# A two-layer graph attention kernel: running sums stored and crossing rows gathered, and half of a weighing given to ScalarE

### What is the reference?

```python
h = jnp.maximum(_layernorm(x), 0.0)
# twice: W1 without, W2 with the residual
feat = (h @ W).reshape(N, H, D)                      # 4 heads of 64
e = leaky_relu(sum(feat * al)[src] + sum(feat * ar)[dst], 0.2)
a = softmax of e over the edges of each dst
rst = segment_sum(feat[src] * a[:, :, None], dst)    # + h in layer 2
h = elu(rst)
x = x + h
# then the message network over the edges and the update network over the nodes
```

### Which lines change?

Both layers store every pair of running sums to DRAM (R1, R2). After the loop GpSimd gathers the one row per partition that has to be mended, and this row stands in for `cap`, whose two updates per step go. `add_even` now waits until the store of three steps ago has landed, since the ring is reused. In layer 2 ScalarE weighs every second tile, with four activations of 64 columns. The copy of x into Xfull stays in 98 pieces.

```diff
@@ -68,6 +68,8 @@
     by_src = dram("by_src", [EDGES + 1, ROW], I32)
     end_of = dram("end_of", [P * NODE_TILES, 1], I32)
     H1 = dram("H1", [EDGES, D], F32)
+    R1 = dram("R1", [EDGES, D], F32)
+    R2 = dram("R2", [EDGES, D], F32)
     F2 = dram("F2", [EDGES + 1, FROW], F32)
     Xfull = dram("Xfull", [N_NODES, D], F32)
     GS = dram("GS", [EDGES, HIDDEN], F32)
@@ -687,7 +689,6 @@
             xring = t_("xring", [P, FR, 2, D])
             val = t_("val", [P, 2, 2, D])
             acc = t_("acc", [P, 3, 2, D])
-            cap = t_("cap", [P, D])
             ex = t_("ex", [P, 2, 2, D])
             h1 = t_("h1", [P, FR, 2, D])
             early = high[:, :, :].rearrange("p t f -> p (t f)")
@@ -704,6 +705,7 @@
             fix_er = t_("fix_er", [P, HEADS])
             f2fix_own = fix_er[:, :]
             rfix = t_("rfix", [P, D])
+            rgot = t_("rgot", [P, 2, D])
             hfix = t_("hfix", [P, D])
             xfix = t_("xfix", [P, D])
             ofix = t_("ofix", [P, D])
@@ -746,11 +748,17 @@
             x_in = [sm(f"x_in{s}") for s in range(FR)]
             x_out = [sm(f"x_out{s}") for s in range(FR)]
             (w_in, w_hi, w_lo) = ([sm(f"{n}{s}") for s in range(2)] for n in ("w_in", "w_hi", "w_lo"))
+            rgot_zero, rgot_in = sm("rgot_zero"), sm("rgot_in")
+            a_ready, odd_made = sm("a_ready"), sm("odd_made")
+            r_out = [sm(f"r_out{s}") for s in range(3)]
+            q_out = [sm(f"q_out{s}") for s in range(3)]
             r2_ready, f2_even, mw1e_in, mw1e_hi, hi_made, lo_made, fix_low = (sm(n) for n in (
                 "r2_ready", "f2_even", "mw1e_in", "mw1e_hi", "hi_made", "lo_made", "fix_low"))
 
             sorted_rows = by_dst.rearrange("(p t) w -> p t w", t=TILES)
             h1_rows = H1.rearrange("(p t) w -> p t w", t=TILES)
+            r_rows = R1.rearrange("(p t) w -> p t w", t=TILES)
+            q_rows = R2.rearrange("(p t) w -> p t w", t=TILES)
             f2_rows = F2[0:EDGES, :].rearrange("(p t) w -> p t w", t=TILES)
             w_dram = {"mw1": mW1[0:2 * D, :], "mw2": mW2, "uw1": uW1, "uw2": uW2}
 
@@ -787,11 +795,19 @@
                         sp.wait_ge(h1_made, G_ + 1)
                         sp.dma_start(h1_rows[:, 2 * G_:2 * G_ + 2, :], pair(h1, G_)).then_inc(h_out[G_ % FR], 16)
 
+                    def store_r(G_):
+                        sp.wait_ge(acc_made, G_ + 1)
+                        sp.dma_start(r_rows[:, 2 * G_:2 * G_ + 2, :], acc[:, G_ % 3, :, :]).then_inc(r_out[G_ % 3], 16)
+
+                    def store_q(G_):
+                        sp.wait_ge(acc2_made, G_ + 1)
+                        sp.dma_start(q_rows[:, 2 * G_:2 * G_ + 2, :], acc[:, G_ % 3, :, :]).then_inc(q_out[G_ % 3], 16)
+
                     def store_f2(G_):
                         sp.wait_ge(f2_made, G_ + 1)
                         sp.dma_start(f2_rows[:, 2 * G_:2 * G_ + 2, :], f2[:, G_ % FR, :, 0:FROW]).then_inc(g_out[G_ % FR], 16)
 
-                    staged(PAIRS, (store_f2, 12), (store_h, 6), (load_f, 0))
+                    staged(PAIRS, (store_f2, 12), (store_h, 6), (store_r, 4), (load_f, 0))
 
                     def load_hx(G_):
                         if G_ >= FR:
@@ -809,7 +825,11 @@
                         sp.dma_start(stages[n % 2].rearrange("p (k n) -> p k n", k=per),
                                      w_dram[name][k0 * P:(k0 + per) * P, :].rearrange("(k p) n -> p k n", p=P)).then_inc(w_in[n % 2], 16)
 
-                    for G_ in range(PAIRS):
+                    for G_ in range(PAIRS + 2):
+                        if G_ >= 2:
+                            store_q(G_ - 2)
+                        if G_ >= PAIRS:
+                            continue
                         load_hx(G_)
                         if G_ >= FREE_AT and (G_ - FREE_AT) % PER_CHUNK == 0 and (G_ - FREE_AT) // PER_CHUNK < len(chunks):
                             load_weights((G_ - FREE_AT) // PER_CHUNK)
@@ -836,6 +856,17 @@
                     pool.indirect_dma_start(out=xfix[:, :], out_offset=None, in_=x,
                                             in_offset=bass.IndirectOffsetOnAxis(ap=dst0_i[:, 0:1], axis=0)).then_inc(xfix_in, 16)
 
+                    def fetch_sums(table, out_of, k):
+                        if k == 0:
+                            pool.wait_ge(rgot_zero, 1)
+                        for s in range(3):
+                            pool.wait_ge(out_of[s], 16 * len(range(s, PAIRS, 3)))
+                        pool.sem_inc(apart, 1)
+                        pool.indirect_dma_start(out=rgot[:, k, :], out_offset=None, in_=table,
+                                                in_offset=bass.IndirectOffsetOnAxis(ap=edge_i[:, 0:1], axis=0),
+                                                bounds_check=EDGES - 1, oob_is_err=False).then_inc(rgot_in, 16)
+
+                    fetch_sums(R1, r_out, 0)
                     pool.wait_ge(hfix_made, 1)
                     for s in range(FR):
                         pool.wait_ge(h_out[s], 16 * len(range(s, PAIRS, FR)))
@@ -883,6 +914,7 @@
                     while t < TILES:
                         write_row(t)
                         t += 1
+                    fetch_sums(R2, q_out, 1)
                     pool.wait_ge(xf_made, 1)
                     pool.sem_inc(apart, 1)
                     pool.indirect_dma_start(out=Xfull, out_offset=bass.IndirectOffsetOnAxis(ap=edge_i[:, 1:2], axis=0),
@@ -911,7 +943,7 @@
                     dve.memset(tb[:, :], 0.0)
                     dve.memset(bb[:, :], 0.0)
                     dve.memset(acc[:, :, :, :], 0.0)
-                    dve.memset(cap[:, :], 0.0)
+                    dve.memset(rgot[:, :, :], 0.0).then_inc(rgot_zero, 1)
                     dve.memset(mw1e_full[:, :], 0.0).then_inc(mw1e_zero, 1)
                     dve.wait_ge(meta_in, 32)
 
@@ -1049,28 +1081,28 @@
 
                     dve.wait_ge(consts, 1)
 
-                    def weigh(G_, source, gate, made):
+                    def weigh(G_, source, gate, made, tiles=2):
                         gate()
-                        for j in range(2):
+                        for j in range(tiles):
                             f_of = source(2 * G_ + j)
                             last = dve.tensor_tensor(val[:, G_ % 2, j, :].rearrange("p (h d) -> p h d", h=HEADS),
                                                      f_of.rearrange("p (h d) -> p h d", h=HEADS),
                                                      a4[:, :, 2 * G_ + j].unsqueeze(2).to_broadcast([P, HEADS, D_HEAD]), ALU.mult)
                         last.then_inc(made, 1)
 
-                    def add_even(G_):
+                    def add_even(G_, out_of):
                         t, a = 2 * G_, G_ % 3
+                        if G_ >= 3:
+                            dve.wait_ge(out_of[a], 16 * (G_ // 3))
                         dve.scalar_tensor_tensor(acc[:, a, 0, :], acc[:, (G_ - 1) % 3, 1, :], cont[:, t:t + 1], val[:, G_ % 2, 0, :],
                                                  ALU.mult, ALU.add)
-                        dve.scalar_tensor_tensor(cap[:, :], val[:, G_ % 2, 0, :], headf[:, t:t + 1], cap[:, :], ALU.mult, ALU.add)
 
                     def add_odd(G_, made):
                         t, a = 2 * G_ + 1, G_ % 3
-                        dve.scalar_tensor_tensor(cap[:, :], val[:, G_ % 2, 1, :], headf[:, t:t + 1], cap[:, :], ALU.mult, ALU.add)
+                        if made is acc2_made:
+                            dve.wait_ge(odd_made, G_ + 1)
                         dve.scalar_tensor_tensor(acc[:, a, 1, :], acc[:, a, 0, :], cont[:, t:t + 1], val[:, G_ % 2, 1, :],
                                                  ALU.mult, ALU.add).then_inc(made, 1)
-
-                    headf = firstf
 
                     def elu(G_):
                         dve.wait_ge(ex_made, G_ + 1)
@@ -1096,7 +1128,7 @@
                         if T < PAIRS:
                             weigh(T, lambda t: fring[:, (t // 2) % FR, t % 2, :], lambda: f_gate(T), val_made)
                         if 1 <= T <= PAIRS:
-                            add_even(T - 1)
+                            add_even(T - 1, r_out)
                         if 3 <= T < PAIRS + 3:
                             elu(T - 3)
                         if 6 <= T < PAIRS + 6:
@@ -1112,7 +1144,8 @@
 
                     last_acc = (PAIRS - 1) % 3
                     dve.wait_ge(c_made, 1)
-                    dve.tensor_tensor(rfix[:, :], C_ps[:, 0:D], cap[:, :], ALU.add).then_inc(rfix_made, 1)
+                    dve.wait_ge(rgot_in, 16)
+                    dve.tensor_tensor(rfix[:, :], C_ps[:, 0:D], rgot[:, 0, :], ALU.add).then_inc(rfix_made, 1)
                     dve.wait_ge(efix_made, 1)
                     dve.drain()
                     dve.scalar_tensor_tensor(hfix[:, :], ex[:, 0, 0, :], -1.0, rfix[:, :], ALU.add, ALU.max).then_inc(hfix_made, 1)
@@ -1122,8 +1155,6 @@
                     dve.wait_ge(f2fix_made, 1)
```

(24 more changed lines are left out.)

### Where does the old version spend its time?

One profiled execution on the slowest core, in us unless ns is written; L12 is line 12 of the kernel. 1 busy time (PEld: TensorE's weight loads), 2 busy tenths in 40 slices (PEclk: granted clock), 3 DMA queues, 4 the chain that ended last, 5 costly groups with the idle time before them and its releaser, 6 DMA issues. The chain is left out here.

```text
span 3294.1 us, 58612 instructions
## 1 busy us (share of the span) xinstructions
PE 2652.3 (81%) x18015; PEld 2311.5 (70%) x18015; DVE 2581.3 (78%) x7197; ACT 1579.9 (48%) x3357; POOL 1553.7 (47%) x1490
## 2 busy tenths in 40 slices
PE   6887863657800007999999979999999999999999
PEld 2666642553400007999999979999999999999998
DVE  8766758887987675666666668888888888888887
ACT  1666642554412223444444445555555555555554
POOL 3666647506777344233333134444444444444443
PEclk7999995898955558999999989999999999999999
DMA  4888863657724432222222123333333333333332
GB/s 102 251 254 247 250 186 102 181 181 112 90 71 140 150 114 79 79 78 78 78 83 83 55 91 92 92 94 94 94 94 92 92 92 91 92 93 94 93 93 66
DMA packets 306332, 378.05 MB, mean 115 GB/s; under 512 B 101846, under 2 KB 243386, under 8 KB 304646
## 3 DMA queue, kind: packets, MB, share of 16 engines
q1 hardware_dynamic: 232406, 250.82, 25.4%
q0 software_dynamic: 73808, 125.88, 15.3%
HBM read 314.89 MB, written 194.32 MB: 155 GB/s over the span
## 5 line engine op out<-in xcount | busy, mean ns | idle before, releaser
L1790 POOL DMA_INDIRECT u_gb<-GS,u_idx x391 | 392.7, 1004 | 776.7 <-ACT u_gb L1880 710.0
L1948 PE MATMUL u_O_ps<-low,u_uT_hi 128*128 128x256 f32 x3128 | 428.7, 279 | 0.0
L1927 PE MATMUL u_U_ps<-low,u_hT_hi 128*128 128x512 f32 x1564 | 428.4, 395 | 0.0
L1511 POOL DMA_INDIRECT m_xin<-Xfull,m_idx x196 | 199.7, 1019 | 421.8 <-ACT m_xn L1632 358.4
L1948 PEld LDWEIGHTS u_O_ps<-low,u_uT_hi 128*128 128x128 f32 x3128 | 393.2, 188 | 0.0
L1900 ACT ACTIVATE u_xn<-u_xt,u_nmr,u_rstd 128x256 f32<-128x256 f32 x391 | 214.1, 595 | 333.2 <-DVE u_nmr L1830 330.9
L1927 PEld LDWEIGHTS u_U_ps<-low,u_hT_hi 128*128 128x128 f32 x1564 | 294.2, 188 | 71.9
L1848 DVE SCALAR_TENSOR_TENSOR u_uT_lo<-u_uT_ps,u_uT_hi 128x512 fp32r<-128x512 f32 x391 | 252.0, 686 | 88.6 <-ACT u_uT_hi L1906 85.0
L1906 ACT ACTIVATE u_uT_hi<-u_uT_ps 128x512 fp32r<-128x512 f32 x391 | 212.2, 595 | 154.4 <-PE u_uT_ps L1938 148.7
L1880 ACT ACTIVATE u_gb<-ub1r 128x512 f32<-128x512 f32 x391 | 225.5, 624 | 95.2 <-DVE u_ua L1860 84.9
L1927 PE MATMUL u_U_ps<-low,u_hT_lo 128*128 128x512 f32 x782 | 263.8, 418 | 2.5 <-DVE u_hT_lo L1842 2.5
(11 more groups left out here) (371 smaller groups left out, 6983.8 us busy)
## 6 DMA issues: line engine op xcount, KB each, us to landing
u_xt<-Xfull SPq DMA_DIRECT2D x195, 256.0 KB
out_dram<-u_ot SPq DMA_DIRECT2D x195, 256.0 KB, 2.8
Xfull<-in_x SPq DMA_DIRECT2D x78, 510.0 KB
GS<-m_gs SPq DMA_DIRECT2D x49, 512.0 KB, 4.3
F<-b_high SPq DMA_DIRECT2D x49, 260.0 KB, 3.7
b_fring<-by_dst SPq DMA_DIRECT2D x49, 256.0 KB, 3.3
H<-b_h SPq DMA_DIRECT2D x49, 256.0 KB, 2.0
b_fring<-H SPq DMA_DIRECT2D x49, 256.0 KB, 2.7
```

The lines of the kernel that those rows point to most:

```text
L1511: pool.indirect_dma_start(out=xin[:, s, j, q, :], out_offset=None, in_=Xfull, in_offset=bass.IndirectOffsetOnAxis(ap=idx[:, s, j, q:q + 1] ...
L1790: pool.indirect_dma_start(out=gb[:, s, j, :], out_offset=None, in_=GS, in_offset=bass.IndirectOffsetOnAxis(ap=idx[:, s, j:j + 1], axis=0), ...
L1927: mm = pe.matmul(U_ps[j][:, :], hT[h_part][:, k, j * P:(j + 1) * P], uw1[w_part][:, k, :], start=((w_part, h_part) == PARTS[0] and k == 0) ...
L1948: mm = pe.matmul(O_ps[:, j * D:(j + 1) * D], uT[u_part][:, j, m, :], uw2[w_part][:, m, :], start=((w_part, u_part) == PARTS[0] and m == 0) ...
```

### What were the times without the change?

| what | value |
|---|---|
| time, median of 3 | 3285.69 us (3283.81 to 3298.09) |
| profiled execution: its own time, span | 3295.87 us, 3294.1 us |
| PE, DVE, ACT, POOL busy | 2652.3, 2581.3, 1579.9, 1553.7 us |
| DMA moved, mean rate | 378.05 MB, 115 GB/s |
| layer 1 loop, by the sums on VectorE | 525.8 to 728.6 us |
| layer 2 loop, by the sums on VectorE | 936.2 to 1205.9 us |

### What was predicted before the run?

Bounds: the ring through TensorE in layer 1; GpSimd's writes, then VectorE in layer 2. Layer 1 -6, memsets -0.5, layer 2 -24, its end +6: about -24 us, giving 3262 us, 8 in 10 between 3246 and 3284.

### Did it help?

New time over old: 0.9867, so faster.

| | before | after |
|---|---|---|
| time, median of 4 runs each | 3284.75 us (3282.08 to 3298.09) | 3243.11 us (3241.97 to 3246.46) |
| ratio, 95% interval | | 0.9867 (0.9839 to 0.9895) |
| profiled execution: its own time, span | 3295.87 us, 3294.1 us | 3246.46 us, 3244.7 us |

The kernel became 1.33% faster, about 42 us by the medians and 49 us between the two traces: the profiled execution of before lies near the upper end of its runs. The forecast was 24 us, and the time lies 3 us under its range.

A forecast was written before the change was run, and what follows sets the result against it.

The forecast's parts named there:

- Layer 1, forecast 6 us: Layer 1's edge loop: at most 0.27 us per step comes back, about as little during lookups at lower clock; 6 us.
- Layer 2's loop, forecast 24 us: Layer 2's edge loop: last 24 steps lose 1.13 us each, 27 us, less 3 us for DMA: 24 us.
- the 27 us forecast for these 24 steps: Layer 2's last 24 steps, set by VectorE: two updates (0.8 us) and one weighing (0.33 us) less per step; 27 us.
- The 3 us that were taken back for a saturated DMA: Layer 2's late steps: 256 KB more per step keeps DMA busy 3.4 us against a 3.27 us step; 3 us back.
- While GpSimd was the limit: Layer 2 up to about step 25: GpSimd's indirect writes are the limit, 43 issues in 60 us; nothing comes back.
- 18 us had been forecast: Layer 2 as a whole, its loop and its longer end together: 18 us less.
- The end of layer 2, forecast plus 6 us: End of layer 2: gather behind GpSimd's last writes, then correction; 1.3 us issue, 2.5 landing, 3 correction, less slack: plus 6 us.
- The gather of layer 1 off the path: Layer 1's end: the gather ends before the product that it is added to; no cost in the sum.
- The way to the other side: Rival: DMA saturates, VectorE waits for its ring, 0.7 us in 70 steps: 3305 us; slower by over 0.5%: 0.07.

The follow-up runs named there:

- three traces with steps of 3.65 us: Kernel after, unchanged, twice (3246.46 us profiled, then 3248.6 us), and the kernel after with layer 2 as before (3270.71 us).
- four with 3.90 us: Kernel before, unchanged, twice (3295.87, 3288.95 us); layer 2 changed alone (3270.54 us); kernel after with layer 1's two updates put back (3262.76 us).
- the first pair of traces: Profiled executions of the kernels before and after, both unchanged: 3295.87 us and 3246.46 us.
- the second: Both kernels unchanged, traced once more: before 3288.95 us, after 3248.6 us, one run each.
- the one with a single fall: Kernel after with the two updates per step put back on VectorE in layer 1, into an unused tile: 3262.76 us, ratio 0.9916.

### Why the direction was right and the size too small

The time fell by 42 us, from 3284.75 to 3243.11 us, where 24 us less (3262 us, with a range from 3246 to 3284 us) had been forecast. The main cause of the outcome is that VectorE lost two updates of 0.40 us per step in both layers and one weighing of 0.33 us per step in layer 2. With layer 1 changed alone the kernel took 0.60% less (20 us, 13 to 26), with layer 2 changed alone 0.84% less (28 us, 22 to 33). A step is the work on two tiles of edges; each layer has 49.

- **Layer 1, forecast 6 us: this step failed, it is worth about 20.** The forecast said that a steady step could come down only from 3.91 to 3.64 us, since a ring takes that long: TensorE transposes and multiplies, ScalarE makes the hi copy, VectorE subtracts to get the lo part, and TensorE goes on with that. This much held: the step became 3.65 us. Three things were wrong with the sum. First, the 0.25 us come back in all 42 steps from the first lo subtraction to the drain of the loop, those with GpSimd's lookups too: with the two updates put back into the new kernel this stretch was 10.5 us longer. The forecast's own 0.27 us times 42 is 11 us, and its sum had 6. Second, the filling of the loop was left out. Before the ring is closed VectorE sets the first six steps, busy 18.9 of 20.7 us; there the updates count in full: the 20.7 us to the first lo subtraction became 16.0. Third, the forecast took TensorE's low clock during the lookups as given, but it goes with the length of the step. In three traces with steps of 3.65 us the clock stayed full over the 80 us with most of the lookups, in four with 3.90 us it averaged 0.77 to 0.98 there, and the layer took 191 to 193 us against 207 to 221, the most where the clock was lowest. With four unused products per step in the old kernel the clock was full there and the later steps of 5 us were gone, at equal work of VectorE.
- **Layer 2's loop, forecast 24 us: near in size, 29 us in the trace, but not term by term.** Steps in which weights are split as well lost 1.13 us (7.01 to 5.88), as forecast, though the forecast had read their length as 7.36 us, which only one of the twelve had. Late steps lost 1.07 us (4.41 to 3.34). Of the 27 us forecast for these 24 steps, 24.5 came in the first pair of traces and 26 in the second. The 3 us that were taken back for a saturated DMA did not fall due: at 305 GB/s and a share of 0.93 VectorE was still busy 31.7 of 33.4 us. While GpSimd was the limit 2 to 4 us came back, where none was forecast; that they come from the first steps is only read from the step lengths. VectorE's wait for GpSimd's writes grew from 26 to 50 us, which is why 55 us less of work shortened the loop by 29. Together with the longer end of the layer 18 us had been forecast; the 28 us (22 to 33) measured with layer 2 changed alone lie above that, while its trace shows about 20, and this difference stays open.
- **The end of layer 2, forecast plus 6 us: right.** There the one row per partition is gathered and the correction follows. 9.6 us from the last sum of the loop to the last write became 16.1, plus 6.5 us; with layer 1 changed alone it stayed at 8.7 us.
- **The gather of layer 1 off the path: right.** It was issued at 702.0 us and had landed at 704.9, the product it is added to ran at 718.6 us.
- **The way to the other side (the stores land after more than two steps and VectorE waits for its ring of three pairs): it did not happen.** A store of sums landed in 2.3 us at the median and 5.6 at most, against more than two steps of 3.3 us or longer. In VectorE's groups the sum that waits for the ring has 0.1 us of idle time in all. Its price was also summed wrongly: 0.7 us in 70 steps less the gain of 24 us gives 3311 us, not 3305. The Trainium skill, "DMA: Bandwidth & Descriptors", section "Anatomy of one DMA — SWDGE (gpsimd) path", gives about 2.0 us plus the bytes at 436 GB/s for one DMA that GpSimd issues; for 256 KB that makes an estimate of 2.6 us. The trace is near it with 2.3 us, though these stores went by another queue.

That idle phases between bursts of TensorE let its clock swing between half and full is also told in the Trainium skill, "TensorE: Matmul & The Clock Gate", section "HAM oscillation — how this bites in real kernels". The traces agree that it swings, 0.77 before and 1.00 after over the same 80 us; the idle phases of the page's example are waits for DMA and longer than those here, of about 2 us ahead of the turn. What stays open is why the number of falls (stretches at 1.2 GHz) differs between executions of one kernel, so the share of the clock in the 20 us is not fixed. The three traces with steps of 3.90 us and more falls took 5 to 13 us longer over the 42 steps than the one with a single fall. With the unused products the kernel took between 7.6 us less and 0.7 us more, and they lengthened 19 steps by 0.13 us themselves, so by them the clock is worth not more than about 10 us, and nothing is within the interval.

### What carries over to other kernels?

If work is taken from an engine that is only slightly slower than a ring through other engines, count the small difference in every step, and count the filling of the pipeline, where the ring does not exist yet, in full. A low granted clock in such a stage is not a constant: ask whether TensorE will idle less in the shorter steps. Where another engine limits part of a stage, as GpSimd's issues do here, most of the saved time turns into waiting there, so the gain is read from the steps that remain; and a stage that begins earlier gives some of it back if that engine is not ready earlier (3.5 us here, with layer 1 changed alone).

### What did the runs show of the hardware that was not expected?

- Two executions of the kernel before, at the same steady step of 3.90 us, had a granted clock of 0.77 and 0.94 over the same 80 us, and 8 us between their layers 1. TensorE's weight loads waited 1.8 to 2.0 us ahead of the turn in such a step; with 1.75 us in steps of 3.65 us, and with 1.5 to 1.65 us beside the unused products, no fall was seen once the clock was full.
- The DMA engines moved 294 GB/s at a share of 0.89 over 80 us of layer 1 and 305 GB/s at 0.93 over 33 us of layer 2 of the new kernel. VectorE's waits show none for a DMA in either stretch.
- Four copies of 64 columns on ScalarE took 1.05 us together; each instruction lasts 0.33 us, and they overlap. In the late steps of layer 2 VectorE's odd sum took 0.55 us beside them, and 0.48 us in the steps with weights, where it starts after they are done. This matches the 0.07 us by which the late step (3.34 us) missed the forecast 3.27 us; that the one slows the other was not tested.
